# Attention layer on eight cores: key and value projections in 64-row halves, the sources' norm folded into weights, and x read transposed

## The chip, the cores and the metric

The kernel runs on the 8 cores of one Trainium2 chip, one program on all, with 512 of the 4096 target rows on each. The metric is the device time of the slowest core in microseconds. One execution was profiled on the slowest of its cores, core 5.

## The reference

One graph-attention layer, D = 512, 8 heads of 64, 4096 sources (`x`) and 4096 targets (`h_target`), then a residual norm with `x`:

```python
hs = layer_norm(h_source, ln1_scale, ln1_bias)   # sources: x
ht = layer_norm(h_target, ln1_scale, ln1_bias)
...
q = (ht @ Wq + bq).reshape(T, H, HD) / jnp.sqrt(jnp.float32(HD))
k = (hs @ Wk + bk).reshape(S, H, HD)
v = (hs @ Wv + bv).reshape(S, H, HD)
logits = jnp.einsum('thd,shd->hts', q, k)
logits = jnp.where(edge_mask[None] != 0, logits, NEG)
probs = jax.nn.softmax(logits, axis=-1)
ctx = jnp.einsum('hts,shd->thd', probs, v).reshape(T, D)
attn = ctx @ Wo + bo
...
ht = layer_norm(ht + attn, ln2_scale, ln2_bias)
ff = jax.nn.gelu(ht @ W1) @ W2
return ht + ff        # then layernorm(x + this)
```

`nodemask` (all ones in these inputs) masks sources and targets. `edge_mask` is `adj`, transposed on the host for each core's targets.

## The kernel before

Every core computes keys and values of all 4096 sources and attends its 512 targets to them. Sources come in 8 chunks of 512 (**periods** 0 to 7). A period has 16 **units**: for each of 4 pairs of heads (m), the 4 tiles of 128 sources (j). Work is written out engine by engine, with semaphores, in `attempt`; the lists of `plan` say which extra work stands beside which unit on PE.

- **Scores** (L1001, tile `s_ps`): for both heads of the pair, three fp32r products (high x high, low x high, high x low, since every fp32 operand is kept as a high and a low fp32r part), each over 64 rows of the array. The two heads use the two row halves.
- **exp** on ACT (L573; L577 in halves) with the pair's shift as bias, **mask** on DVE (L703), **sums** of probabilities on DVE (L720), and two units later the **products** with v (L1012, fp32, two column halves of 64, tile `acc_ps`).
- **Projections** (L986, `project`): a task is one 128-wide block of keys ("K", chunk, m) or one tile of values ("V", chunk, tile) or queries ("Q", m): 12 matmuls of 128 rows and 512 columns. ACT copies the high part of the result (L513, L518), DVE makes the low part of a key (L682). Between the two units of a pair stands one whole task.
- **The sources' norm**: rows of `x` are loaded (L335), DVE takes statistics (L629, L634), GpSimd the inverse deviation (L429), ACT normalises (L500), GpSimd or DVE multiplies by the norm's scale (L434, L665), DVE adds its bias (L657), PE turns the tile (L966), ACT and DVE split it into `zt` high and low (L510, L676).
- In period 0 each pair of heads takes its **shift**, the largest score of its first unit: DVE reduces (L692), PE turns the maxima (L1019), DVE reduces again (L694, L696), and ACT's first exponential of the pair waits for it.
- **After period 7**: denominators, the product with Wo (L1053), norm, and the feed-forward part (L1115, L1125). A second block repeats everything in a careful form when a flag says that a denominator was out of range.

SP issues every load in program order; a load whose buffer is still in use holds all loads behind it. The opening before the first scores makes V of chunk 0, the normalised targets, Q0 to Q2 and K(0,0).

## Time and profile before

| what | value |
|---|---|
| median of 3 runs | 645.71 us (645.10 to 647.78) |
| profiled execution, as timed | 647.64 us |
| its span, core 5 | 645.8 us |
| spans of the other cores | 640.8 to 643.3 us |
| mean granted TensorE clock, core 5 / others | 0.959 / 0.967 to 0.975 |
| PE / DVE / ACT / POOL busy | 587.6 / 518.8 / 279.3 / 154.0 us |
| HBM read / written | 32.79 / 1.05 MB |

PE is TensorE's matmuls, PEld its weight loads, DVE VectorE, ACT ScalarE, POOL GpSimd, SP the engine that issues the loads. Busy time is the union of an engine's instructions; a matmul lasts longer (some 0.39 us) than the distance to the next one, so starts tell its cost better than durations. The granted clock is a share of full speed: 1.00 is 2.4 GHz, 0.5 is 1.2 GHz.

### The profile page before, as it was taken

How to read it: one execution, taken by the hardware profiler on the slowest of the kernel's cores; microseconds unless marked ns; L12 is line 12 of the kernel's file. 1: busy time of each engine (PE TensorE's matmuls, PEld its weight loads, DVE VectorE, ACT ScalarE, POOL GpSimd, SP SyncE). 2: the span in 40 equal slices, each digit the busy share in tenths (PEclk: the TensorE clock that was granted, in tenths of full speed). 3: DMA queues.
4: the chain of work that ended last, by engine and by line, in shares of the span. 5: the costliest groups of instructions: out<-in, count | busy, mean ns of one | idle time of the engine just before them, and what ended most of it. 6: DMA issues, size and time to landing. Idle time of an engine off the chain costs nothing.

```text
span 645.8 us, 7923 instructions; the slowest of 8 cores (640.8 to 645.8 us)
## 1 busy us (share of the span) xinstructions
PE 587.6 (91%) x2829; PEld 361.6 (56%) x2829; DVE 518.8 (80%) x671; ACT 279.3 (43%) x357; POOL 154.0 (24%) x104
## 2 busy tenths in 40 slices
PE   1879789799899999999999999999999995999992
PEld 0657444455555565555655555555555454888872
DVE  4896978689999999999999999988897728334344
ACT  3433453255445445444454454444444531433320
POOL 1653401122123322223222232100000022544421
PEclk9779989799999999999999999999999897999997
DMA  7700213200110021020011001002004930000001
GB/s 196 261 1 32 65 34 60 71 18 32 50 50 17 17 83 32 17 82 17 18 55 59 18 17 65 1 1 99 1 1 133 322 131 1 2 0 1 1 0 70
DMA packets 15966, 34.42 MB, mean 53 GB/s; under 512 B 1456, under 2 KB 1456, under 8 KB 15920
## 3 DMA queue, kind: packets, MB, share of 16 engines
q1 hardware_dynamic: 15920, 33.85, 16.7%
q8 instruction: 24, 0.39, 0.3%
q14 instruction: 22, 0.18, 0.1%
HBM read 32.79 MB, written 1.05 MB: 52 GB/s over the span
## 4 chain that ended last, share of the span: by engine, by line
PE 74%; DVE 11%; issue 7%; ACT 3%; POOL 2%; DMA 1%; SPq 0%; POOLq 0%; DVEq 0%; ACTq 0%
PE w_ps L986 23%; PE acc_ps L1012 17%; PE s_ps L1001 16%; PE acc_ps L1115 6%; DVE prob L703 3%; PE s_ps L1125 2%; PE acc_ps L1125 2%; PE acc_ps L986 2%; PE w_ps L966 2%; DMA rows<-in_ln_bias 1%; PE w_ps L1026 1%; DVE stats L629 1%; PE acc_ps L1053 1%; DVE sums L720 1%; ACT prob L573 1%
## 5 line engine op out<-in xcount | busy, mean ns | idle before, releaser
L703 DVE TENSOR_TENSOR prob<-prob,edge 128x1024 f32<-128x1024 f32 x128 | 163.0, 1273 | 23.9 <-ACT prob L573 17.4
L573 ACT ACTIVATE prob<-s_ps,top 128x1024 f32<-128x1024 f32 x115 | 128.3, 1116 | 117.5 <-PE s_ps L1001 92.6
L720 DVE TENSOR_TENSOR sums<-sums,prob 128x1024 f32<-128x1024 f32 x120 | 148.9, 1241 | 4.2
L1001 PE MATMUL s_ps<-q,kst 64*128 64x512 f32 x768 | 125.4, 432 | 5.0 <-ACT prob L573 3.5
L1012 PE MATMUL acc_ps<-prob,v 128*64 128x512 f32 x512 | 127.9, 622 | 0.0
L429 POOL TENSOR_TENSOR rstd<-var_e,minus_half 128x1 f32<-128x1 f32 x44 | 46.5, 1059 | 298.5 <-DVE var_e L636 298.5
L1001 PEld LDWEIGHTS s_ps<-q,kst 64*128 64x128 f32 x768 | 63.1, 186 | 79.2 <-issue 42.5
L986 PE MATMUL w_ps<-zt,wkv 128*128 128x512 f32 x372 | 95.6, 405 | 0.7 <-DVE q L682 0.5
L986 PE MATMUL w_ps<-wkv,zt 128*128 128x512 f32 x336 | 84.7, 401 | 0.0
L986 PEld LDWEIGHTS w_ps<-zt,wkv 128*128 128x128 f32 x372 | 68.2, 191 | 25.0 <-issue 9.2
L468 POOL TENSOR_TENSOR w<-w_raw,w 128x1024 fp32r<-128x1024 f32 x16 | 38.3, 2394 | 155.4 <-ACT w L597 155.4
L986 PEld LDWEIGHTS w_ps<-wkv,zt 128*128 128x128 f32 x336 | 60.9, 188 | 22.1 <-issue 10.2
L1012 PEld LDWEIGHTS acc_ps<-prob,v 128*64 128x64 f32 x512 | 32.1, 140 | 63.0 <-issue 55.5
L914 DVE TENSOR_TENSOR q<-prob,q 128x512 fp32r<-128x512 f32 x16 | 28.2, 1766 | 47.2 <-ACT q L617 47.2
L434 POOL TENSOR_TENSOR z<-z,rows 128x512 f32<-128x512 f32 x30 | 56.1, 1875 | 12.1 <-ACT z L500 12.1
L1115 PE MATMUL acc_ps<-q,w 128*128 128x512 f32 (+1 forms) x216 | 48.0, 376 | 3.4 <-DVE q L676 3.4
L1115 PEld LDWEIGHTS acc_ps<-q,w 128*128 128x128 f32 x216 | 38.8, 199 | 10.5 <-DVE q L676 4.0
L513 ACT ACTIVATE kst<-w_ps,cols 128x512 fp32r<-128x512 f32 x31 | 21.4, 690 | 48.9 <-PE w_ps L986 48.9
L518 ACT COPY v<-w_ps 128x512 f32<-128x512 f32 x28 | 16.4, 587 | 48.1 <-PE w_ps L986 48.1
L597 ACT CAST w<-w_raw 128x1024 fp32r<-128x1024 f32 x16 | 16.7, 1052 | 42.8 <-PE s_ps L1125 41.6
L966 PE MATMUL w_ps<-ident,z 128*128 128x128 f32 x112 | 18.3, 289 | 16.5 <-DVE z L657 12.4
L500 ACT ACTIVATE z<-z,shift_m,rstd_m 128x512 f32<-128x512 f32 x32 | 25.8, 819 | 10.6 <-DVE shift_m L649 10.5
(111 smaller groups left out, 520.0 us busy)
## 6 DMA issues: line engine op xcount, KB each, us to landing
z<-in_x SPq DMA_DIRECT2D x32, 256.0 KB, 2.6
adj<-in_adj_t SPq DMA_DIRECT2D x16, 512.0 KB, 3.9
w_raw<-in_w SPq DMA_DIRECT2D x4, 2048.0 KB, 20.3
v<-in_Wv SPq DMA_DIRECT2D x2, 512.0 KB, 9.8
ht<-in_h_target SPq DMA_DIRECT2D x4, 256.0 KB, 8.9
sums<-in_Wq SPq DMA_DIRECT2D x2, 512.0 KB, 10.0
...
```

Source lines behind the costliest of these rows:

```text
L429: pool.tensor_tensor(rstd[:, n % 2, tile], var_e[:, n % 2, tile], mem["minus_half"][:, tile], ALU.pow).then_inc(rstd_ok, 1)
L434: pool.tensor_tensor(rows[:, q], rows[:, q], scale1, ALU.mult).then_inc(z_scaled, 1)
L468: pool.tensor_tensor(w12[:, f % WR, 1], raw(f), w12[:, f % WR, 0].bitcast(F32), ALU.subtract).then_inc(f_lo_ok, 1)
L573: act.activation(prob[:, u % PR], s_ps[:], ACT.Exp, bias=top[:, 2, m:m + 1], scale=QSCALE).then_inc(exp_ok, 2)
L703: dve.tensor_tensor(prob[:, u % PR], prob[:, u % PR], edge[:, p % 2, j].unsqueeze(1).broadcast_to([P, 2, T]), ALU.mult).then_inc(prob_ok, 1)
L720: dve.tensor_tensor(sums[:, m], first, prob[:, u % PR], ALU.add).then_inc(added, 1)
L914: dve.tensor_tensor(g_lo[:, f % GR], g32[:, f % 2], g_hi[:, f % GR].bitcast(F32), ALU.subtract).then_inc(g_lo_ok, 1)
L966: last = pe.transpose(result[:, k * P:(k + 1) * P], rows[:, q, k * P:(k + 1) * P], ident[:])
L986: last = pe.matmul(result, x, y, start=(k == 0 and i == 0), stop=(k == KT - 1 and i == 2))
L1001: last = pe.matmul(s_ps[:, h], kst[rows, m, b, j * P:(j + 1) * P], q[rows, m], start=(i == 0), stop=(i == 2))
L1012: last = pe.matmul(acc_ps[rows, m], v_sb[:, p % 2, j, m * P + h * HD:m * P + (h + 1) * HD], prob[:, u % PR, h], start=((p, j) == (FIRST, 0 ...
L1115: last = pe.matmul(up_bank(f)[:, targets], w12[:, f % WR, b, cols], h2t[a][:, k, targets], start=(k == 0 and i == 0), stop=(k == KT - 1 an ...
```

## The change

The fast path becomes a function of its own, `fast`, with its own order (`fast_plan`) and buffers (`fast_regions`); the careful path stays as it was. If any entry of `nodemask` isn't 1, the flag is set and the careful path runs, so the fast one has no node mask.

1. **Norm folded.** With r = 1/std and m = mean of a source row, hs @ W = r * (x @ (scale * W) - m * colsum(scale * W) + std * (bias @ W)) (and bk beside the last term). Wk and Wv are multiplied by the norm's scale while they are split (L1637 on ACT). The last two terms are one more product per task, over 64 rows of the array (`rank_product`, L2124): `rank_w` holds the column sums and bias terms (made once by `rank_sums`, fp32, L2168), `rank_x` holds -m and std of 512 sources as rows. The factor r goes into the exponential's scale for keys (L1733) and into the copy of v (L1690).
2. **x twice.** Rows of `x` are still loaded for statistics (two buffers, L1421), and `x` transposed on the host is loaded straight into the layout that the projections need (L1426); ACT and DVE split it (`x_hi` L1646, `x_lo`). PE turns no x.
3. **The statistics as rows.** -m and std, high and low, are columns over partitions (`x_cols`, 128 x 16). They go to HBM (`cols_out` L1443), come back as 4 rows of 512 in one load of single elements (`rows_in` L1452) and are copied to three more partition groups (`rows_again` L1458); ACT makes `rank_x` of them (`rank_rows` L1666).
4. **Key and value at once.** `project_both` runs a key task and a value task in one loop of 24 slots; in each slot one of them has the upper 64 rows, the other the lower 64 (L2151), in part 1 the other way round. A part of 12 slots stands between the two units of a pair, in period 0 both parts in one pair.
5. Targets come first in the opening, V of chunk 0 is made in period 0, and Q3 in the opening.

PE in a steady period. What stood here before, per pair of units: scores, 12 full matmuls of one task, in every second pair four transposes of x (`w_ps<-ident,z`), scores, products:

```order
151 L986 MATMUL w_ps<-wkv,zt 128x512 x12
152 L966 MATMUL w_ps<-ident,z 128x128 x4
153 L1001 MATMUL s_ps<-q,kst 128x512 x6
154 L1012 MATMUL acc_ps<-prob,v 64x512 x4
155 L1001 MATMUL s_ps<-q,kst 128x512 x6
156 L986 MATMUL w_ps<-zt,wkv 128x512 x12
157 L1001 MATMUL s_ps<-q,kst 128x512 x6
158 L1012 MATMUL acc_ps<-prob,v 64x512 x4
159 L1001 MATMUL s_ps<-q,kst 128x512 x6
```

The end of a part 1 now; 24 single rows of L2151, alternating between value and key, stand ahead of L2124 (`f_` marks the tiles of `fast`):

```order
443 L2151 MATMUL f_w_ps<-f_zt,f_wkv 128x512
444 L2151 MATMUL f_w_ps<-f_wkv,f_zt 128x512
445 L2124 MATMUL f_w_ps<-f_rank_w,f_rank_x 128x512
446 L2124 MATMUL f_w_ps<-f_rank_x,f_rank_w 128x512
447 L2184 MATMUL f_s_ps<-f_q,f_kst 128x512 x6
448 L2195 MATMUL f_acc_ps<-f_prob,f_v 64x512 x4
449 L2184 MATMUL f_s_ps<-f_q,f_kst 128x512 x6
450 L2151 MATMUL f_w_ps<-f_zt,f_wkv 128x512
```

The transposes are gone, the 12 slots are pairs, and every second pair of units ends its projection with the two rank products.

ACT in period 0, units 13 to 16 (L1733 is the exponential, L1684 and L1690 the copies of a key and a value task, L1666 `rank_rows`):

```order
55 L1646 CAST f_zt<-f_xt 128x4x128
56 L1733 ACTIVATE f_prob<-f_s_ps,f_top,f_x_scale 128x1024 x2
57 L1684 CAST f_kst<-f_w_ps 128x512
58 L1690 ACTIVATE f_v<-f_w_ps,f_x_rstd 128x512
59 L1666 CAST f_rank_x<-f_rows 128x512
60 L1733 ACTIVATE f_prob<-f_s_ps,f_top,f_x_scale 128x1024 x3
```

The copy of the rank rows, which waits for the last of the four small loads, stands ahead of the exponential of unit 16; in steady periods it stands 7 units after the columns are made, here 2.

SP in the opening, now:

```order
1 L1462 DMA f_ht<-in_h_target 128x512 x4
2 L1463 DMA f_cols<-in_cols 128x20
3 L1434 DMA f_rows<-in_ln_scale 128x512
4 L1434 DMA f_rows<-in_ln_bias 128x512
5 L1439 DMA f_sums<-in_Wq 128x2x512 x2
6 L1421 DMA f_z<-in_x 128x512 x2
7 L1470 DMA f_rows<-in_bk_row 1x512
8 L1421 DMA f_z<-in_x 128x512 x2
9 L1426 DMA f_xt<-in_xt 128x4x128 x4
10 L1439 DMA f_sums<-in_Wk 128x2x512 x2
```

Before, two tiles of x came first, then the norm's rows, Wv, two more tiles of x, the targets, Wq and Wk. Now the third and fourth tile of x (row 8) wait for DVE's statistics of the first two.

The core of the diff:

```diff
+def fast_plan():
...
+    first = ((("V", 0, 0), ("V", 0, 1)), (("K", 0, 1), ("V", 0, 2)), (("K", 0, 2), ("V", 0, 3)), (),
+             (("K", 0, 3), ("V", 1, 0)), (("K", 1, 0), ("V", 1, 1)), (("K", 1, 1), ("V", 1, 2)), (("K", 1, 2), ("V", 1, 3)))
+    for pair, both in enumerate(first):
+        if both:
+            fill[2 * pair] = (both, (0, 1))
+    for p in range(1, NC - 1):
+        for m in range(PAIRS):
+            both = (("K", p, PAIRS - 1) if m == 0 else ("K", p + 1, m - 1), ("V", p + 1, m))
+            u = UNITS * p + QT * m
+            fill[u], fill[u + 2] = (both, (0,)), (both, (1,))
+    fill[UNITS * (NC - 1)] = ((("K", NC - 1, PAIRS - 1),), (0, 1))
+    for u in sorted(fill):
+        both, parts = fill[u]
+        if 1 in parts:
...
+    def moment_tiles(u):
+        p, at = u // UNITS, u % UNITS
+        if p == 0:
+            return [(2, at - 6)] if 6 <= at < 6 + QT else []
+        return [(p + 2, at)] if p + 2 < NC and at < QT else []
...
+    def rank_due(u):
+        p, at = u // UNITS, u % UNITS
+        if p == 0:
+            return {7: [1], 15: [2]}.get(at, [])
+        return [p + 2] if p + 2 < NC and at == 13 else []
...
+        def load_x(c, q):
+            i = QT * c + q
+            if i >= HEAD_X:
+                sp.wait_ge(x_stats_ok, i - HEAD_X + 1)
+            sp.dma_start(z[:, i % HEAD_X], x_rows[c, q]).then_inc(z_in[i % HEAD_X], 16)
...
+        def load_xt(c, q):
+            if c > 0:
+                sp.wait_ge(x_lo_ok, QT * (c - 1) + q + 1)
+            sp.dma_start(xt[:, :, q * P:(q + 1) * P], xt_cols[c, q]).then_inc(xt_in[q], 16)
...
+        def cols_out(c):
+            sp.wait_ge(x_cols_ok, 2 * (c + 1))
+            sp.dma_start(scr_cols[c % 2], x_cols[:].rearrange("p r q -> p (r q)").bitcast(F32)).then_inc(rank_dma, 16)
...
+        def rows_in(c):
+            if c == 0:
+                sp.wait_ge(ident_ok, 7)
+            else:
+                sp.wait_ge(rank_x_ok, c)
+            sp.wait_ge(rank_dma, 80 * c + 16)
+            with nc.allow_non_contiguous_dma(reason="columns of statistics become rows"):
+                sp.dma_start(rank_raw[0:4].rearrange("r (q p) -> r q p", q=QT),
+                             scr_cols[c % 2].rearrange("p (r q) -> r q p", r=4)).then_inc(rank_dma, 16)
...
+        def rows_again(c):
+            sp.wait_ge(rank_dma, 80 * c + 32)
+            for at in (32, 64, 96):
+                sp.dma_start(rank_raw[at:at + 4], rank_raw[0:4]).then_inc(rank_dma, 16)
...
+        def x_hi(c, q):
+            act.wait_ge(xt_in[q], 16 * (c + 1))
+            if c > 1:
+                wait_filled(act, ("K", c - 2, PAIRS - 1))
+            cols = slice(q * P, (q + 1) * P)
+            act.copy(zt[c % 2][0][:, :, cols], xt[:, :, cols]).then_inc(x_hi_ok, 1)
...
+        def rank_rows(c):
+            act.wait_ge(rank_dma, 80 * (c + 1))
+            if c > 1:
+                wait_filled(act, ("K", c - 2, PAIRS - 1))
+            act.copy(rank_x[:, c % 2], rank_raw).then_inc(rank_x_ok, 1)
...
+        def x_lo(c, q):
+            dve.wait_ge(x_hi_ok, QT * c + q + 1)
+            hi, lo = zt[c % 2]
+            cols = slice(q * P, (q + 1) * P)
+            dve.tensor_tensor(lo[:, :, cols], xt[:, :, cols], hi[:, :, cols].bitcast(F32), ALU.subtract).then_inc(x_lo_ok, 1)
...
+        def rank_product(task):
+            c, i = task[1:]
+            cols = slice(i * P, (i + 1) * P)
+            pe.wait_ge(rank_x_ok, c + 1)
+            pe.wait_ge(rank_w_ok, 2 if task[0] == "V" else 1)
+            if task[0] == "V":
+                x, y = rank_x[UPPER, c % 2, cols], rank_w[UPPER]
+            else:
+                x, y = rank_w[LOWER, cols], rank_x[LOWER, c % 2]
+            pe.matmul(task_bank(task), x, y, start=False, stop=True).then_inc(filled, 1)
...
+        def project_both(both, part):
+            if part == 0:
+                for task in both:
+                    free_bank(task)
+                    wait_operands(task)
+            else:
+                pe.wait_ge(halves, place[both[-1]] + 1 - first_both + (both[0] != ("V", 0, 0)))
+            for k in range(KT):
+                for i, (a, b) in enumerate(((0, 0), (1, 0), (0, 1))):
+                    for n, task in enumerate(both):
+                        x, y = product(task, (UPPER, LOWER)[(n + part) % 2], k, a, b)
+                        last = pe.matmul(task_bank(task), x, y, start=((part, k, i) == (0, 0, 0)), stop=False)
+                        if (k, i) == (KT - 1, 2) and (part == 0 or task == ("V", 0, 0)):
+                            last.then_inc(halves, 1)
+            if part == 1:
+                for task in reversed(both):
+                    if task == ("V", 0, 0):
+                        pe.wait_ge(halves, 3)
+                    rank_product(task)
...
+        def rank_sums(i):
+            w_raw = (wk_raw, wv_raw)[i]
+            for half in range(2):
+                pe.wait_ge(w_in[1 + i][half], 16)
+            pe.wait_ge(rank_cols_ok, 10)
+            pe.wait_ge(cols_in, 32)
+            for k in range(KT):
+                last = pe.matmul(rank_ps[i], rank_cols[:, k], w_raw[:, k], start=(k == 0), stop=(k == KT - 1 and i == 1))
+            if i == 0:
+                last = pe.matmul(rank_ps[i], bk_at, bk_row, start=False, stop=True)
+            last.then_inc(rank_sum_ok, 1)
...
+        for u in range(0, len(units), 2):
+            scores(u)
+            if u == 0:
+                rank_sums(1)
+            both, parts = fill.get(u, ((), ()))
+            if len(both) == 1:
+                project(both[0])
+            elif both:
+                for part in parts:
+                    if u not in apart or part == 0:
+                        project_both(both, part)
+                    if units[u][0] == 0 and units[u][2] == 0 and part == 0:
+                        turn_tops(units[u][1])
+            if u in after:
+                (denominators if after[u][0] == "D" else spread_inverse)(after[u][1])
+            scores(u + 1)
+            if u in apart:
+                project_both(both, 1)
+            for v in (u - 2, u - 1):
+                if v >= 0:
+                    products(v)
+            if u == len(units) - 4:
...
 def program(nc, io):
...
-        mem = regions(ctx, nc)
         scr["out_of_range"] = ctx.enter_context(nc.sbuf_tensor("out_of_range", [1, 1], I32))
-        with nc.Block() as block:
-            engines = attempt(nc, io, scr, mem, careful=False)
+        with ExitStack() as first, nc.Block() as block:
+            engines = fast(nc, io, scr, fast_regions(first, nc))
...
+    shared["xt"] = a["x"].T
```

## Rows read from the trace of the kernel before

Busy rows of a window give, for its stretch, the length, each engine's busy time with its count of instructions (PE, PEld, DVE, ACT, POOL), the granted clock, the DMA share and GB/s.

**Rows 1.** Page, busy time, share of the span and instructions of each engine.
```profile
PE 587.6 (91%) x2829; PEld 361.6 (56%) x2829; DVE 518.8 (80%) x671; ACT 279.3 (43%) x357; POOL 154.0 (24%) x104
```

**Rows 2.** Windows: periods 0, 1, one of the four steady ones, and 6.
```profile
57.60:133.40 75.80, 63.51 (x291) 35.61 (x290) 60.03 (x89) 31.76 (x41) 14.01 (x11) 0.91 0.21 53
133.40:189.90 56.50, 54.63 (x273) 31.01 (x274) 55.20 (x69) 27.52 (x32) 13.30 (x8) 1.00 0.11 38
...
299.10:353.60 54.50, 54.50 (x274) 31.04 (x272) 53.26 (x66) 27.32 (x32) 13.01 (x8) 1.00 0.12 39
...
408.20:461.80 53.60, 53.60 (x266) 30.06 (x264) 47.52 (x47) 23.95 (x26) 0.91 (x1) 1.00 0.09 31
```

**Rows 3.** Cores: the shortest span.
```profile
core 7: 640.8 us, clock 0.975
```

**Rows 4.** Timeline, PE and ACT, a steady pair: start us, us, instruction, count.
```profile
299.13 0.96 PE L1001 MATMUL s_ps<-q,kst 64*128 64x512 f32 x6
300.03 3.00 PE L986 MATMUL w_ps<-zt,wkv 128*128 128x512 f32 x12
302.96 0.97 PE L1001 MATMUL s_ps<-q,kst 64*128 64x512 f32 x6
...
303.07 0.69 ACT L513 ACTIVATE kst<-w_ps,cols 128x512 fp32r<-128x512 f32 x1 [1.70 <-PE w_ps L986]
...
303.86 1.94 PE L1012 MATMUL acc_ps<-prob,v 128*64 128x512 f32 x8
305.73 0.96 PE L1001 MATMUL s_ps<-q,kst 64*128 64x512 f32 x6
```

**Rows 5.** Timeline, PE and ACT, the end of the opening.
```profile
43.67 5.46 PE L986 MATMUL acc_ps<-zt,wq 128*128 128x512 f32 x12 [1.45 <-ACT zt L510]
...
52.12 2.88 PE L986 MATMUL acc_ps<-zt,wq 128*128 128x512 f32 x12
54.84 2.88 PE L986 MATMUL w_ps<-zt,wq 128*128 128x512 f32 x12
57.65 0.97 PE L1001 MATMUL s_ps<-q,kst 64*128 64x512 f32 x6
...
61.87 1.12 ACT L573 ACTIVATE prob<-s_ps,top 128x1024 f32<-128x1024 f32 x1 [3.42 <-PE w_ps L986]
```

**Rows 6.** DVE by line and shape, steady period; the last row: period 0. Busy, mean ns.
```profile
L703 DVE TENSOR_TENSOR prob<-prob,edge 128x1024 f32<-128x1024 f32 x16 | 20.4, 1274 | 0.3 <-issue 0.3
L657 DVE SCALAR_TENSOR_TENSOR z<-rows,nm,z 128x512 f32<-128x512 f32 x4 | 3.0, 745 | 0.0
L629 DVE BATCH_NORM_STATS2 stats<-z 128x6 f32<-128x512 f32 x4 | 2.7, 685 | 0.0
L676 DVE TENSOR_TENSOR zt<-w_ps,zt 128x512 fp32r<-128x512 f32 x4 | 2.7, 682 | 0.0
L634 DVE BATCH_NORM_AGGREGATE mv<-stats 128x2 f32<-128x6 f32 x4 | 0.7, 182 | 0.1
...
L703 DVE TENSOR_TENSOR prob<-prob,edge 128x1024 f32<-128x1024 f32 x16 | 19.6, 1224 | 8.0 <-ACT prob L573 6.9 <-ACT prob L577 1.1
```

**Rows 7.** Page, costliest groups: ACT's exponential and plain copy.
```profile
L573 ACT ACTIVATE prob<-s_ps,top 128x1024 f32<-128x1024 f32 x115 | 128.3, 1116 | 117.5 <-PE s_ps L1001 92.6
...
...
L518 ACT COPY v<-w_ps 128x512 f32<-128x512 f32 x28 | 16.4, 587 | 48.1 <-PE w_ps L986 48.1
```

**Rows 8.** Timeline, DVE, the first use of the norm's rows.
```profile
10.53 0.69 DVE L665 TENSOR_TENSOR z<-z,rows 128x512 f32<-128x512 f32 x1 [2.96 <-DMA rows<-in_ln_bias]
```

**Rows 9.** DMA: a queue of the page; two issues, KB each, us to landing.
```profile
q1 hardware_dynamic: 15920, 33.85, 16.7%
...
z<-in_x SPq DMA_DIRECT2D x32, 256.0 KB, 2.6
...
nm_i<-in_nodemask SPq DMA_DIRECT2D x1, 18.0 KB, 3.6
```

**Rows 10.** Groups by line and shape: fp32 matmuls, two instructions for each.
```profile
L1053 PE MATMUL acc_ps<-z,sums 128*128 128x512 f32 x16 | 7.8, 612 | 0.0
```

More of the change, by code:

```diff
@@ new lines, in fast_regions, with sb, in_turn @@
+def fast_regions(ctx, nc):
+    mem = {}
+    def sb(name, shape, dt=F32, stack=ctx):
+        mem[name] = stack.enter_context(nc.sbuf_tensor("f_" + name, shape, dt))
+    def in_turn(first, then):
+        with ExitStack() as stack:
+            for args in first:
+                sb(*args, stack=stack)
+        for args in then:
+            sb(*args)
+    in_turn([("wkv", [P, 4, KT, D], F32R)], [("w12_raw0", [P, FT // 2, 2 * D])])
+    in_turn([("zt", [P, 2, 2, KT, CH], F32R)], [("w12_raw1", [P, FT // 2, 2 * D])])
+    in_turn([("wq", [P, 2, KT, D], F32R)], [("prob", [P, PR, 2, T])])
+    in_turn([("kst", [P, PAIRS, 2, CH], F32R), ("v", [P, 2, QT, D])], [("w12", [P, WR, 2, 2 * D], F32R)])
+    in_turn([("q", [P, 2, PAIRS, T], F32R), ("tq", [P, 2, KT, T], F32R)], [("hg", [P, 2, H, T], F32R)])
+    sb("xt", [P, KT, CH])
+    sb("z", [P, HEAD_X, D])
+    sb("edge", [P, 2, QT, T], U8)
+    sb("adj", [P, QT // 2, T], I32)
+    sb("sums", [P, PAIRS, 2, T])
+    sb("ht", [P, QT, D])
+    sb("rows", [P, 5, D])
+    sb("rank_w", [P, D], F32R)
+    sb("rank_x", [P, 2, CH], F32R)
+    sb("ident", [P, P])
+    sb("ones", [P, HD])
+    sb("cols", [P, 5, KT])
+    sb("nm_i", [P, ST + QT], I32)
+    sb("nm", [P, ST + QT])
+    sb("stats", [P, QT, 6])
+    sb("mv", [P, 2, QT, 2])
+    sb("var_e", [P, QT])
+    sb("rstd", [P, QT])
+    sb("minus_half", [P, QT])
+    sb("x_stats", [P, HEAD_X, 6])
+    sb("x_mv", [P, QT, 2])
+    sb("x_var", [P, QT])
+    sb("x_rstd", [P, 3, QT])
+    sb("x_scale", [P, 3, QT])
+    sb("x_std", [P, QT])
+    sb("x_cols", [P, 4, QT], F32R)
+    sb("top", [P, 4, PAIRS])
+    sb("den", [P, 2, PAIRS, QT, 2])
+    sb("worst", [P, 4])
+    sb("out_of_range_f", [1, 1])
+    sb("warm", [P, 1])
+    for name, shape in (("acc_ps", [P, PAIRS, T]), ("s_ps", [P, 2, T]), ("w_ps", [P, 2, CH])):
+        mem[name] = ctx.enter_context(nc.psum_tensor("f_" + name, shape, F32))
+    return mem
@@ L1176, in _ @@
                 engines["tensor"](pe)
-        with nc.Block() as block:
-            again = attempt(nc, io, scr, mem, careful=True)
+        with ExitStack() as second, nc.Block() as block:
+            again = attempt(nc, io, scr, regions(second, nc), careful=True)
             def if_out_of_range(eng, work):
```

869 lines of the change are left out of this document (857 added, 12 removed).

## The prediction

> **What bounds the kernel now.** Core 5 is profiled: span 645.8 us, 647.64 us as timed; the median of the three runs is 645.71, 1.9 below. The durations below are this execution's, and the sum of differences is carried to the median at the end. The page's busy row comes first: PE is at 91%, DVE at 80% [rows 1]. A share of the whole span hides the stages, so next the windows, cut where a period begins (a period is one chunk of 512 sources, 16 units) [rows 2]. Period 0 lasts 75.8 us, period 1 56.5, the four steady ones 54.5 to 54.7, period 6 53.6. In a steady period PE is busy for all 54.5 us and DVE for 53.3. Both are full. A change pays only if it relieves both, and this one does. Core 7 is 5 us shorter [rows 3]; core 5 lost that in period 0, where its granted clock was 0.91.
>
> The PE rows of one pair of units [rows 4] give the unit of account. Start to start: scores 0.90, a projection of 12 matmuls 2.93, scores 0.90, the products of two units 1.87; together 6.60. Twelve full matmuls that follow twelve of their shape take 2.72 [rows 5] (the starts at 52.12 and 54.84), 0.227 each. So in a steady pair each projection pays 2.93 - 2.72 = 0.21 us more, where the array goes from 64-row to 128-row work; scores pay it too, and (0.90 - 0.21) / 3 = 0.23 us is one slot of two 64-row matmuls that run side by side.
>
> **PE in a steady period.** Projections become 64-row pairs: 12 slots of 0.235 (I take the dearer end) = 2.82 instead of 2.72. Two of four shape changes go, those on either side of the projection. A pair of units then takes scores 0.80, projection 2.82, scores 0.79, products 1.87: 6.28. Every second pair has one rank slot more: 6.52. The 16 transposes of x go: 54.5 - 8 x 6.60 = 1.7 us a period. Eight pairs: 51.2 us. The same rows of x are read twice now, by row and transposed; DMA is busy for 0.12 of a steady period [rows 2], and its queue is a period ahead, so that is hidden.
>
> **DVE in a steady period.** The four additions of the norm's bias, 0.745 each, go [rows 6], and most of the small scale instructions. Statistics (0.69 + 0.18) stay. The low part of x is a subtraction like that of the transposed x, 0.68. The key's low part is a plain subtraction, 0.68 for 0.74. GpSimd's multiplications by the norm's scale go; beside them masks average 1.274 us, while in period 0, with the fewest of them, they average 1.224 [rows 6], so 32 large instructions gain about 1.6. From 53.3 DVE falls to about 47. That is under 51.2, so PE stays the bound.
>
> **ACT's new place in the chain.** The pair that ends a projection now hands ACT both the key and value copies ahead of the next exponential. The last matmul of the projection of rows 4 started near 302.65 and ACT's copy at 303.07, 0.42 later [rows 4]; here it starts at 3.63 in the pair. Then come the key copy (0.59 [rows 7]), the value copy with its scale (0.69, as that copy with a bias [rows 4]), and in units 6 and 10 the copy of x (0.59). Copies start 0.1 apart less than they last. The exponential (1.12, 1.20 with a scale) ends at 6.3, or 6.85 with x. PE wants its successor at 6.52: 0.33 lost twice a period. **Steady period: 51.9.** Bounds for this loss are 0 (other work covers it) and 0.6 in all eight pairs, 5 us.
>
> Sums: period 1 56.6 to 51.9, -4.7; periods 2 to 5, -2.8 and three times -2.6, -10.6; period 6 (no x work) 53.7 to 51.2, -2.5. Period 7 has one projection, left at full rows: nothing. The end drops a few mask instructions: -0.3. Together **-18.1**.
>
> **The opening** works against it (Q0 to Q3 are the query projections, K00 the first key projection). (1) The layer norm of the targets comes first. Its bias row landed at 10.5 [rows 8] behind 0.5 MB; now 1 MB is ahead: 12.1. (2) Four tiles at 0.75 + 0.75 + 0.87 + small ones, then half of Wq's low part and four takes of 0.68: targets are ready at 26, where the first query projection began at 43.7 [rows 5]. (3) SP's queue waits: x tiles 2 and 3 need a buffer that DVE frees only after that. Loads take 2.6 [rows 9], so statistics end at 31.4; behind them in the queue come x transposed (33) and Wk (38). (4) The low parts of x end at 35, the columns of statistics at 36.3; out to HBM 2.1 to 2.6: 39. Then **one load of 2048 single elements**, X us; then three copies over partitions, 3.3, and a copy by ACT, 0.6. (5) PE: Q0 26 to 31.2 (12 matmuls, mostly at half clock, took 5.46 before [rows 5]), Q1 to 34; Q2 waits until ACT, behind x, has taken Q0: 40. The fp32 sums (5 at 7.8 / 8 = 0.97 [rows 10]) to 44.8, Q3 47.5, K00 50.3. (6) ACT takes K00 at 51.5, then scales both halves of Wv, 53.9; DVE makes V's low half (1.5) and only then takes K00: 56.1. First scores at 56.2, against 57.65.
>
> **X** has no row. From below: any load, 2.6. From above: packets of 2 KB, 16.7% of 16 engines' span over 15920 packets = 0.108 us on one engine [rows 9], 2048 packets on 16 engines: 13.8. The node mask's 128 small packets landed in 3.6 us behind two x tiles [rows 9], at most 1.0 more than an x tile alone, so packets of few bytes are cheap. I take 6. Then the rank row is there at 49, 1.3 before K00 wants it.
>
> **Period 0.** After the first scores PE does V's fp32 sums (61) and 12 slots before it turns the maxima; exp 0 starts at 65.2, before 61.9 [rows 5]. PE's work up to the next period: 16 scores at 0.69 (11.0), seven projected pairs of 25 slots (5.9 each, 41), seven products (13.1), four turns of the maxima with the wait for the first half (0.9 each), fp32 sums 3.9: 72.6. Waits: 3.1 around exp 0, 1.4 in unit 6, which has no projection, 1.5 where DVE brings the maxima of unit 8 late, 2.6 for exponentials behind two copies. Period 1 could start at 56.2 + 81.2 = 137.4. But ACT stands before exp 16 until the rank row of chunk 2 is there: its columns are done at 131.6 (DVE, unit 13); 2.2 + X + 1.1 + 2.0 + 0.6 gives 143.5, then exp 1.2. PE's scores 17 wait for it, 3.7 late: 141.1, before 133.4. **+7.7.** All of it at the full clock; PE idles less than before. At 0.91 it would be 6 more.
>
> **Sum:** 647.6 - 18.1 + 7.7 = 637.2 for the profiled execution; the median lies 1.9 below: 635.3. I predict **635**.
>
> A rule speaks against the element load. The Trainium skill, "DMA: Bandwidth & Descriptors", has a strided last dimension become one descriptor per element (Rules for kernel authors), and a DMA use no more engines than divide its slowest dimensions (Why a DMA increments its semaphore by 16 and not by 1), four here; at its floor of about 10.5 ns a packet, an estimate is 5.4 us plus a load's fixed part, near my X.
>
> **Rivals.**
> A, the sum: 635, own range 627 to 643. Chance 0.55.
> B, **the opening is not longer.** For: it has fewer projections, no transposes of x and less GpSimd work beside DVE; the waits counted in period 0 may overlap. Against: SP's queue stands behind DVE. Without the +7.7: 627.6, and with a period of 51.2: 624. Chance 0.17.
> C, **the ends of pairs bind more.** DVE's buffers or ACT's two copies hold PE 0.2 more in each of 48 pairs: 635 + 9.6 = 645. For: DVE must take the key before the bank is used again, with 0.75 us to spare. Against: DVE's load is 47 of 52. Chance 0.12.
> D, **slower: the element load decides.** With the packets' 2 KB price X is 13.8. The first scores come 7.8 - 1.3 = 6.5 later, exp 16 another 7.8: 649.6. From X = 12 on the change loses (each us counts twice). If four engines alone share them at that price, 512 packets are 55 us, and much more is lost. For: the wait has ACT, and behind it everything. Against: the node mask. Chance 0.13.
> E, **the change does not do what it says:** the two 64-row halves don't run side by side. Twelve slots of 0.23 come on top in each of 62 halves: 635 + 171, over 800. Against: scores do exactly this at 0.23 a pair. Chance 0.03.
>
> **The numbers.** A measurement tells about 0.5% (3.2 us) from no change: 642.5 to 648.9 is the same. A and B are faster, 0.72; C is the same, 0.12; D and E slower, 0.16. The range, 620 to 651, holds A, B, C and most of D; it leaves out E, a load far slower than 2 KB packets, and an opening shorter than before by more than 4.
>
> **What would show it.** Steady periods of 51.9 between first scores (54.5 before), pairs of projection matmuls 0.23 to 0.24 apart, and no 0.2 us gap between scores and projection. DVE near 47 us busy per period. First scores at 56; ACT waiting for a DMA before exp 16, with period 1 starting at 141. The forecast is wrong in its mechanism if slots of the projection exceed 0.25, and in its size if the element load lands in over 10 us or if PE stands for DVE in steady periods.

## The result and the profile after

The kernel is slower: **698.12 us** median of 10 runs (694.24 to 750.04) against 646.09 before (10 runs, 644.74 to 697.88), ratio **1.078 [1.076, 1.081]**, where 635 (620 to 651) was forecast. Executions in which part of the chip ran at a lower clock than the rest are left out of the ratios and of the medians below; without them the change gives 696.4. Traces are compared on core 0 throughout; core 0 of the kernel before spanned 641.1 us, here 694.7.

The page after, busy rows, packets and the chain:

```profile
PE 585.8 (84%) x3527; PEld 378.4 (54%) x3527; DVE 470.0 (68%) x570; ACT 274.2 (39%) x362; POOL 75.8 (11%) x62
...
DMA packets 50629, 43.24 MB, mean 62 GB/s; under 512 B 19633, under 2 KB 36017, under 8 KB 50578
...
PE f_w_ps L2151 17%; PE f_acc_ps L2195 12%; PE f_s_ps L2184 10%; DMA f_rows<-scr_cols 8%; PE f_acc_ps L2298 7%; DMA f_adj<-in_adj_t 4%; DVE f_prob L1888 3%; PE f_acc_ps L2308 3%; PE f_s_ps L2308 3%; DMA scr_cols<-f_x_cols 2%; DVE f_sums L1909 2%; ACT f_prob L1733 1%; SPq L1458 1%; PE f_w_ps L2209 1%; PE f_acc_ps L2236 1%
```

The rows of a busy window give PE, PEld, DVE, ACT and POOL, then the granted clock, the DMA share and GB/s, as [rows 2] do. PE and DVE do no more work than before [rows 1], DVE 49 us less; PE's share falls from 91% to 84%. The chain says what the kernel waits for: the load of single elements (`f_rows<-scr_cols`) holds 8% of the span, the adjacency loads 4%. The windows of periods 0, 1, 2 and 6, on core 0:

```profile
64.50:159.20 94.70, 78.55 (x514) 49.99 (x514) 55.56 (x79) 33.74 (x47) 2.40 (x2) 0.89 0.28 60
159.20:227.10 67.90, 55.58 (x362) 33.70 (x360) 47.97 (x57) 26.92 (x33) 1.01 (x1) 0.90 0.29 64
227.10:285.40 58.30, 52.77 (x362) 32.66 (x360) 47.50 (x55) 26.47 (x33) 1.91 (x1) 0.94 0.23 55
...
458.60:509.10 50.50, 50.50 (x362) 32.02 (x360) 42.72 (x38) 23.54 (x25) 0.00 (x0) 1.00 0.10 32
```

Period 6, which loads no x and turns no statistics, lasts 50.5, 3.2 less than before. Period 2 lasts 58.3: PE idles for 5.5 of it, and the granted clock is 0.94. On core 0, from before to after: first scores at 53.9 and 64.5 (+10.6), period 0 74.3 and 94.7 (+20.4), period 1 +11.3, periods 2 to 5 together +13.3, period 6 -3.2, the rest +1.4.

What stands in the way in period 1: SP's timeline with DVE's first row after its wait, the waits for the whole span (us, times, longest), and two steps of the chain (start, us):

```profile
197.85 0.33 SPq L1443 DMA_DIRECT2D scr_cols<-f_x_cols  x1
200.52 0.65 SPq L1452 DMA_DIRECT2D f_rows<-scr_cols  x1
201.21 4.93 SPq L1426 DMA_DIRECT2D f_xt<-in_xt  x1
209.94 1.86 SPq L1458 DMA_DIRECT2D f_rows<-f_rows  x3
211.85 0.44 SPq L1431 DMA_DIRECT2D f_adj<-in_adj_t  x1
...
215.83 0.69 DVE L1868 TENSOR_SCALAR f_edge<-f_adj 128x1024 uint8<-128x1024 int32 x1 [7.81 <-DMA f_adj<-in_adj_t]
```

```profile
DVE f_edge L1868 <- DMA f_adj<-in_adj_t: 51.7, 6, 10.2
...
ACT f_rank_x L1666 <- DMA f_rows<-f_rows: 11.4, 4, 9.2
```

```profile
200.52 9.41 DMA f_rows<-scr_cols
211.85 3.96 DMA f_adj<-in_adj_t
```

The element load takes 9.41 us. SP waits for it at L1458, since the copies need its data, and the adjacency of the next period, behind them in program order, is issued at 211.85 and lands at 215.81. DVE has stood for it for 7.8 us, and with DVE the masks, the products and the exponentials. The adjacency has one buffer, which DVE frees at 202.0 and wants full again at 208.0; a load of 3.96 would fit between, if it were issued at once. This comes back in every period from 1 to 5. The sixth of the waits, 10.2, is in period 0 and has another cause, shown below.

### The profile page after: what moved, and what is told of

Read it like the earlier page. It is cut to its first block, busy times and chain, and to the rows that moved or that the text cites. A ratio compares the mean times of both kernels' runs of the same rounds, so it can differ in the third digit from the quotient of the medians.

```text
span 694.7 us, 9263 instructions; the slowest of 8 cores (681.8 to 694.7 us)
## 1 busy us (share of the span) xinstructions
PE 585.8 (84%) x3527; PEld 378.4 (54%) x3527; DVE 470.0 (68%) x570; ACT 274.2 (39%) x362; POOL 75.8 (11%) x62
## 4 chain that ended last, share of the span: by engine, by line
PE 56%; DMA 15%; DVE 8%; issue 4%; ACT 4%; SPq 2%; ACTq 0%; POOLq 0%; POOL 0%; DVEq 0%
PE f_w_ps L2151 17%; PE f_acc_ps L2195 12%; PE f_s_ps L2184 10%; DMA f_rows<-scr_cols 8%; PE f_acc_ps L2298 7%; DMA f_adj<-in_adj_t 4%; DVE f_prob L1888 3%; PE f_acc_ps L2308 3%; PE f_s_ps L2308 3%; DMA scr_cols<-f_x_cols 2%; DVE f_sums L1909 2%; ACT f_prob L1733 1%; SPq L1458 1%; PE f_w_ps L2209 1%; PE f_acc_ps L2236 1%
## 5 line engine op out<-in xcount | busy, mean ns | idle before, releaser
L1733 ACT ACTIVATE f_prob<-f_s_ps,f_top,f_x_scale 128x1024 f32<-128x1024 f32 x114 | 137.7, 1208 | 176.8 <-PE f_s_ps L2184 146.8
L2151 PE MATMUL f_w_ps<-f_zt,f_wkv 64*128 64x512 f32 x720 | 182.2, 401 | 9.8 <-DVE f_kst L1861 9.8
L2151 PE MATMUL f_w_ps<-f_wkv,f_zt 64*128 64x512 f32 x768 | 188.3, 400 | 0.0
L1888 DVE TENSOR_TENSOR f_prob<-f_prob,f_edge 128x1024 f32<-128x1024 f32 x128 | 156.2, 1220 | 46.5 <-ACT f_prob L1733 35.4
L2195 PE MATMUL f_acc_ps<-f_prob,f_v 128*64 128x512 f32 x512 | 136.6, 654 | 20.5 <-DVE f_prob L1888 20.5
L2151 PEld LDWEIGHTS f_w_ps<-f_zt,f_wkv 64*128 64x128 f32 x720 | 138.1, 192 | 27.7 <-DVE f_kst L1861 10.5
L1909 DVE TENSOR_TENSOR f_sums<-f_sums,f_prob 128x1024 f32<-128x1024 f32 x120 | 147.0, 1225 | 4.2
L2151 PEld LDWEIGHTS f_w_ps<-f_wkv,f_zt 64*128 64x128 f32 x768 | 142.5, 192 | 12.0 <-issue 0.8
L2184 PE MATMUL f_s_ps<-f_q,f_kst 64*128 64x512 f32 x768 | 124.1, 427 | 29.0 <-ACT f_prob L1733 16.4
L2184 PEld LDWEIGHTS f_s_ps<-f_q,f_kst 64*128 64x128 f32 x768 | 71.7, 193 | 96.8 <-ACT f_prob L1733 30.1
L1868 DVE TENSOR_SCALAR f_edge<-f_adj 128x1024 uint8<-128x1024 int32 x16 | 11.7, 732 | 51.7 <-DMA f_adj<-in_adj_t 51.7
L1684 ACT CAST f_kst<-f_w_ps 128x512 fp32r<-128x512 f32 x32 | 18.8, 588 | 51.8 <-PE f_w_ps L2124 51.8
L1758 ACT CAST f_w<-f_w_raw 128x1024 fp32r<-128x1024 f32 x16 | 16.7, 1048 | 42.8 <-PE f_s_ps L2308 41.6
## 6 DMA issues: line engine op xcount, KB each, us to landing
f_sums<-in_Wq SPq DMA_DIRECT2D x2, 512.0 KB, 10.4
```

The costliest lines, as they stand in the source:

```text
L1733: act.activation(prob[:, u % PR], s_ps[:], ACT.Exp, bias=top[:, 3, m:m + 1], scale=scale).then_inc(exp_ok, 2)
L1888: dve.tensor_tensor(prob[:, u % PR], prob[:, u % PR], edge[:, p % 2, j].unsqueeze(1).broadcast_to([P, 2, T]), ALU.mult).then_inc(prob_ok, 1)
L1909: dve.tensor_tensor(sums[:, m], first, prob[:, u % PR], ALU.add).then_inc(added, 1)
L2151: last = pe.matmul(task_bank(task), x, y, start=((part, k, i) == (0, 0, 0)), stop=False)
L2184: last = pe.matmul(s_ps[:, h], kst[rows, m, b, j * P:(j + 1) * P], q[rows, m], start=(i == 0), stop=(i == 2))
L2195: last = pe.matmul(acc_ps[rows, m], v_sb[:, p % 2, j, m * P + h * HD:m * P + (h + 1) * HD], prob[:, u % PR, h], start=((p, j) == (0, 0)), ...
```

## Experiments

Each kernel is the changed one with the edit named. The kernel before gave 646.3 beside the first four, 647.2 beside the next four (one execution each), 645.5 beside g1, g2 and g3, and 645.9 beside g4. e1_adj, f1_turned and f2_early rest on two executions each; those of e1_adj gave 676.5 and 684.1. Period lengths are core 0's; its windows are cut some 0.2 ahead of the first row of scores, so that "first scores" reads 64.5 where the row has 64.74.

| kernel | us | first scores | period 0 | period 1 | period 2 | period 6 |
|---|---|---|---|---|---|---|
| before | 646 | 53.9 | 74.3 | 56.6 | 54.7 | 53.7 |
| the change | 696.4 | 64.5 | 94.7 | 67.9 | 58.3 | 50.5 |
| e1_adj | 680.3 | 63.0 | 94.9 | 62.2 | 54.7 | 51.0 |
| e2_p0 | 691.3 | 62.2 | 83.8 | 65.4 | 58.0 | 50.5 |
| e3_both | 665.7 | 64.1 | 84.2 | 60.9 | 54.1 | 51.0 |
| e4_contig | 646.4 | 62.9 | 83.3 | 52.7 | 51.7 | 50.5 |
| f1_turned | 767.2 | 72.6 | 89.6 | 79.2 | 69.2 | 50.5 |
| f2_early | 759.4 | 68.1 | 89.7 | 81.7 | 64.4 | 50.5 |
| f3_full | 777.5 | 72.5 | 93.3 | 79.6 | 72.3 | 54.7 |
| f4_load | 768.9 | 72.5 | 95.9 | 80.7 | 65.7 | 50.5 |
| g1_pe | 648.0 | 63.6 | 84.6 | 51.9 | 51.9 | 50.5 |
| g2_pe_early | 640.0 | 56.0 | 86.1 | 51.9 | 51.9 | 50.5 |
| g3_full | 672.6 | 63.5 | 89.2 | 55.9 | 55.9 | 54.7 |
| g4_pe_only | 654.8 | 63.9 | 94.8 | 52.0 | 51.9 | 50.5 |

**SP's order, apart and together.** e1_adj puts the adjacency load ahead of the three copies in the period loop:

```diff
+            if p + 1 < NC:
+                load_adj(p + 1, 1)
             if p + 2 < NC:
                 rows_again(p + 2)
-            if p + 1 < NC:
-                load_adj(p + 1, 1)
```

> Edit: in SP's loop over periods the second adjacency load of the next period goes ahead of the three copies (rows_again) that wait for the single-element load. Theory 1, the adjacency load stood behind that wait and DVE's edges of unit 10 waited for it (51.7 us in six waits in the changed kernel, some 8 in each of periods 1 to 5): these waits fall to under 1 us each, periods 2 to 5 shrink from about 57.9 to 52, period 1 by some 6, the kernel from 698 to 665-675. Rival, the pairs of units are held by ACT's two copies and DVE's key copy in any case: the wait moves to another row, periods stay over 56, and the kernel gains under 8 us.

e2_p0 puts two adjacency loads and chunk 2's statistics ahead of the final norm's rows in period 0, and ACT's copy of chunk 2's rank rows two units later:

```diff
-        sp.wait_ge(rank_w_ok, 2)
-        for i, n in enumerate(("bo", "ln2_scale", "ln2_bias")):
-            load_rows(n, 2 + i, ln2_in)
         load_adj(1, 1)
         load_adj(2, 0)
         cols_out(2)
         rows_in(2)
         rows_again(2)
+        sp.wait_ge(rank_w_ok, 2)
+        for i, n in enumerate(("bo", "ln2_scale", "ln2_bias")):
+            load_rows(n, 2 + i, ln2_in)
```

> Edit, period 0 only: the adjacency load of period 1 goes ahead of the final norm's three row loads, and ACT's copy of chunk 2's rank rows goes from unit 15 to unit 17. Theory 1: DVE's 10 us wait in unit 10 and ACT's 9 us wait in unit 15 both go, periods 0 and 1 together shrink by 12 to 20 us, the kernel to 678-686. Rival, period 0 is bound by PE and DVE work and these waits cover other work: under 5 us.

e3_both has both edits, with the work whole.

> Edit: both edits together. Theory 1: the gains add, 645 to 660, periods 1 to 5 at 51 to 53 us. If the two edits remove the same wait, the sum is clearly less than the two gains. Rival: stays over 685.

On the slowest core e1 gave 16 us, e2 5, both 31. By the mean span of the eight cores it is 16, 8 and 29 (686.6 falls to 670.3, 678.3 and 657.2): the two gains add, with some 5 us on top that no run explains. All three expected more: e1 and e2 end 5 us above their ranges, e3 6 above its own. In e1 steady periods still last 53 to 55 and DVE still waits 33.8 us for adjacency, where under 1 us each time was expected. SP and the chain of e1, period 1:

```profile
199.54 0.66 SPq L1452 DMA_DIRECT2D f_rows<-scr_cols  x1
200.25 4.90 SPq L1426 DMA_DIRECT2D f_xt<-in_xt  x1
205.19 0.51 SPq L1431 DMA_DIRECT2D f_adj<-in_adj_t  x1
209.18 1.86 SPq L1458 DMA_DIRECT2D f_rows<-f_rows  x3
```

```profile
205.19 5.90 DMA f_adj<-in_adj_t
```

The adjacency load is now issued 5.7 us after the element load, where it was 11.3, and takes 5.90 where it took 3.96. It is out of SP's wait for the elements, but two costs of theirs are left. SP needs 4.90 us to issue the load of x that stands right behind them (0.44 for the next one of its kind), and only then comes to the adjacency; and the adjacency's data are late by 1.9. That a transfer's data wait behind the elements agrees with the Trainium skill, "DMA: Bandwidth & Descriptors" (Queues, rings and completion order): what one engine issues shares one ring on each DMA engine, and each consumes its descriptors in ring order.

**No single elements.** e4_contig is e3_both with the load's source read in contiguous runs, so it leaves out the turn of the statistics into rows:

```diff
-                             scr_cols[c % 2].rearrange("p (r q) -> r q p", r=4)).then_inc(rank_dma, 16)
+                             scr_cols[c % 2].rearrange("(r q a) b -> r q (a b)", r=4, q=QT)).then_inc(rank_dma, 16)
```

> Edit on top of both: the load of statistics as rows reads the same 8 KB in contiguous runs of 512 B instead of 2048 single elements, so it leaves out the turn of the statistics into rows (the rank rows hold other entries). Theory 2, the time from issue to landing of that load (about 9 us in the changed kernel) delays the first scores, since the x tiles of chunk 1 queue behind it: landing in 2 to 3 us, first scores 5 to 7 us earlier, the kernel 5 to 9 us under the one with both edits. Rival, the single elements cost little and the wait was for the Wv load beside it: no change beyond 2 us.

SP of e4_contig, period 2:

```profile
231.10 0.27 SPq L1454 DMA_DIRECT2D f_rows<-scr_cols  x1
231.42 0.39 SPq L1428 DMA_DIRECT2D f_xt<-in_xt  x1
231.85 0.50 SPq L1433 DMA_DIRECT2D f_adj<-in_adj_t  x1
```

It is 19 us less than e3_both, where 5 to 9 was expected. SP issues the load of x in 0.39 where it took 4.9, and the adjacency 0.75 after the load of rows. Steady periods last 51.7, and DVE waits for adjacency no more in these. The opening did not get the expected 5 to 7 us shorter (62.9 against 64.1): something else set the first scores.

**The turn on the way out.** f1_turned is e3_both with the single elements on the side of the write to HBM, and a contiguous load; f2_early adds DVE's earlier take of the first keys, f4_load is the turned write alone on the changed kernel, f3_full has f1's write and full 128-row projections.

```diff
-            sp.dma_start(scr_cols[c % 2], x_cols[:].rearrange("p r q -> p (r q)").bitcast(F32)).then_inc(rank_dma, 16)
+            with nc.allow_non_contiguous_dma(reason="columns of statistics become rows"):
+                sp.dma_start(scr_cols[c % 2].rearrange("p n -> (p n)").rearrange("(n p) -> p n", p=P),
+                             x_cols[:].rearrange("p r q -> p (r q)").bitcast(F32)).then_inc(rank_dma, 16)
...
```

> Edit on top of both order edits: the statistics are turned on their way out (128 rows of 16 single elements each, written to HBM) and come back as 4 contiguous rows, so the 2048 single elements are spread over the DMA's 128-row side; the result is the reference's. Theory 3, the single elements are slow because a load with 4 rows uses few engines: the way out and back takes under 6 us instead of 11, and the kernel is as fast as the one with contiguous runs, 643 to 650. Rival, single elements cost the same however they are spread: the write then takes 9 us and more, and the kernel stays at 660 to 668.

> Edit on top of f1_turned: in the opening DVE takes K00 right after the statistics of the first two tiles of chunk 1, ahead of the third and fourth tile, the edges and V's low part. Theory 4, these held the first scores (PE waited 8.8 us for DVE's key copy): first scores 5 to 8 us earlier, the kernel 4 to 8 us shorter. Rival, what follows (V's weights, maxima) is late anyway and the first exponential stays at 75: under 2 us.

> Edit on top of f1_turned: the two parts of a key-value pair are done as two whole tasks of 12 full 128-row matmuls each, every one with its own rank product; nothing else changes. Theory of the prediction, two changes of array shape at 0.21 us go with the 64-row pairs: periods 2 to 6 get 2.5 to 4 us longer (51.7 to 54-56) and the kernel 18 to 27 us. Rival, the change's steady gain comes from the transposes alone: periods within 1 us, the kernel within 5 us.

> Edit to the changed kernel alone, orders untouched: the statistics turned on the way out as in f1_turned. Theory 1 and 3: the adjacency load of a period leaves some 6 us earlier, DVE's waits for it fall from about 8 to 1 to 3 us a period, the kernel from 698 to 655-672. Rival (the orders are the cause, whatever the load costs): over 685.

All four are 63 to 81 us slower than the change. The chain of f1_turned, one period:

```profile
274.35 15.27 DMA scr_cols<-f_x_cols
...
290.43 8.12 DMA f_adj<-in_adj_t
```

The write of 2048 single elements takes 15.27 us (11.6 to 16.1 in other periods), against 9.41 for the load of as many, and the adjacency, now issued behind it, is later than ever: 77.6 us of waits. Theory 3, that spreading the elements over 128 rows makes them quick, fell. Its rival, that they cost the same however they are spread, fell too: as a write they are dearer, and the kernel lies 99 us above the rival's range. Of f4_load the rival's range (over 685) held, but not for the rival's reason. Two things are to be had from these runs all the same: f2's first scores came 4.5 us before f1's, so DVE's order bears on the opening; and f3's period 6, which has no such write, is 4.2 longer than f1's. f3 in total is 10 above f1, where 18 to 27 was expected.

**The turn on PE.** g1_pe is e3_both without any of the five small transfers: GpSimd spreads the 16 columns over a zeroed tile, PE turns it with four fp32 transposes into a bank that the value task has just left, and ACT copies the bank into the rank rows. The work is whole. g4_pe_only does the same in the order of the changed kernel, so that the round trip through HBM is all that it takes away: the columns' way out, the element load, the three copies, and with them ACT's wait for the copies.

```diff
+        def spread_cols(c):
+            pool.wait_ge(x_cols_ok, 2 * (c + 1))
+            if c > 0:
+                wait_filled(pool, ("R", c - 1))
+            for at in range(4):
+                last = pool.tensor_copy(rank_raw.rearrange("p (q k r) -> p k q r", q=QT, k=4)[:, at, :, 0:4],
+                                        x_cols[:].rearrange("p r q -> p q r").bitcast(F32))
+            last.then_inc(x_rep_ok, 1)
...
+        def turn_cols(task):
+            pe.wait_ge(x_rep_ok, task[1] + 1)
+            result = free_bank(task)
+            for q in range(QT):
+                last = pe.transpose(result[:, q * P:(q + 1) * P], rank_raw[:, q * P:(q + 1) * P], ident[:])
+            last.then_inc(filled, 1)
```

> The order of e3_both, and the statistics turned into rows by the tensor engine: gpsimd spreads the 16 columns over 128, four fp32 transposes of 128x128 write them into a free bank, scalar's copy rounds them into the rank rows; the single-element load, the columns' way out and the three copies are gone, and the work is whole. Theory 1 (all that e4_contig gained came from the element load's absence, and nothing else stands in the way): steady periods on core 0 as in e4_contig, 51.7 us, plus the turn: four transposes took 1.05 us in the opening of the changed kernel, so 52.2 to 52.8; total 645 to 652. Theory 2 (the queue still limits: the adjacency load is late by its own place): steady 54 to 56, total 657 to 668. Theory 3 (the turn in the middle of the stream costs more than its columns, since scalar's copy of it delays an exponential and the bank): steady over 53.5 with DVE not waiting for f_adj. First scores of core 0 at 62 to 63 in theory 1, as DVE's order sets them and not the rank rows.

> The changed kernel in its own order, with the one part of g1_pe that turns the statistics on the tensor engine in place of their way out, the single-element load and the three copies; the work is whole. The order of the rest of the queue is the changed kernel's, with the final norm's rows ahead of two adjacency loads in period 0. Theory 1 (the single-element load and what waits for it is the whole of the loss outside the opening, and the queue's order needs no mending once it is gone): 646 to 652, steady periods 51.9, period 0 at 84 to 87 on core 0, as in g1_pe. Theory 2 (the final norm's rows hold the adjacency loads too, with or without the element load): period 0 at 90 or more, total 653 to 662.

g1_pe came to 648.0, ratio to before 1.004 [1.001, 1.006], with steady periods of 51.9: theory 1, and 0.3 under its period. g4_pe_only came to 654.8: the round trip and what waited for it are 41.6 us of the change (the element load by itself was taken out only in e4_contig). In its period 0 theory 2 held (94.8). There the final norm's rows stand ahead of an adjacency load in SP's order; the changed kernel, SP, DVE, and the load's step in its chain:

```profile
107.48 14.38 SPq L1421 DMA_DIRECT2D f_z<-in_x  x4
121.90 0.43 SPq L1434 DMA_DIRECT2D f_rows<-in_bo  x1
122.38 0.43 SPq L1434 DMA_DIRECT2D f_rows<-in_ln_scale  x1
122.85 0.43 SPq L1434 DMA_DIRECT2D f_rows<-in_ln_bias  x1
...
134.37 0.69 DVE L1868 TENSOR_SCALAR f_edge<-f_adj 128x1024 uint8<-128x1024 int32 x1 [10.18 <-DMA f_adj<-in_adj_t]
```

```profile
123.33 11.02 DMA f_adj<-in_adj_t
```

and g1_pe, where it goes first:

```profile
120.95 3.84 DMA f_adj<-in_adj_t
```

Behind 0.75 MB of rows the load takes 11.02, ahead of them 3.84. DVE has the adjacency 9.6 us earlier. 10 to 11 us is the difference of period 0 between e1 and e3, and between g4 and g1.

**DVE's order in the opening.** g2_pe_early is g1_pe with the take of the first keys moved up:

```diff
-        for q in range(QT):
+        for q in range(2):
             moments_of_x(1, q)
+        take(("K", 0, 0))
+        for q in range(2, QT):
+            moments_of_x(1, q)
         edges(0, 0)
         weights_lo(dve, "V", 1)
-        take(("K", 0, 0))
```

> g1_pe, and DVE takes the first keys' low part ahead of the statistics of chunk 1's tiles 2 and 3, edges(0, 0) and V's low part. Theory 1 (DVE's order sets the first scores): first scores of core 0 4 to 6 us earlier than in g1_pe, at 57 to 59; period 0 ends 2 to 5 us earlier; total 640 to 648, at or below the kernel before (646). Rival (what moves behind the take is late next: chunk 1's statistics and the first mask): first scores earlier, but the end of period 0 within 1 us of g1_pe's, total the same.

What stood there in the changed kernel, timeline:

```profile
54.96 1.15 SPq L1421 DMA_DIRECT2D f_z<-in_x  x2
...
56.01 0.59 ACT L1684 CAST f_kst<-f_w_ps 128x512 fp32r<-128x512 f32 x1 [0.85 <-PE f_w_ps L2124]
...
59.74 0.69 DVE L1814 BATCH_NORM_STATS2 f_x_stats<-f_z 128x6 f32<-128x512 f32 x1 [3.78 <-DMA f_z<-in_x]
...
61.37 1.39 DVE L1868 TENSOR_SCALAR f_edge<-f_adj 128x1024 uint8<-128x1024 int32 x1
62.69 1.40 DVE L1622 SCALAR_TENSOR_TENSOR f_wkv<-f_v,f_cols,f_wkv 128x512 fp32r<-128x512 f32 x2
...
64.01 0.68 DVE L1861 TENSOR_TENSOR f_kst<-f_w_ps,f_kst 128x512 fp32r<-128x512 f32 x1
64.74 1.65 PE L2184 MATMUL f_s_ps<-f_q,f_kst 64*128 64x512 f32 x6 [8.77 <-DVE f_kst L1861]
```

The key's high part is ready at 56.6; DVE stands 3.78 us for tiles of chunk 1, does their statistics, an edge tile and half of V's low part, and takes the key at 64.01. In g2_pe_early it takes it at 55.47 and the first scores start at 56.21. The kernel came to **640.0, ratio to before 0.991 [0.987, 0.995]**: the fastest of all, and 0.9% faster than the kernel before. First scores come 7.6 us before g1_pe's, more than the 4 to 6 expected, and period 1 starts 6.1 earlier. Its windows, periods 0, 1, 2 and 6:

```profile
56.00:142.10 86.10, 75.54 (x522) 48.55 (x522) 61.12 (x86) 36.19 (x52) 10.35 (x12) 0.98 0.33 86
142.10:194.00 51.90, 51.26 (x366) 32.10 (x364) 47.65 (x56) 26.32 (x32) 4.96 (x5) 1.00 0.21 62
194.00:245.90 51.90, 51.26 (x366) 32.18 (x364) 47.94 (x54) 26.45 (x33) 4.96 (x5) 1.00 0.21 62
401.60:452.10 50.50, 50.50 (x362) 32.25 (x360) 42.74 (x38) 23.62 (x25) 0.00 (x0) 1.00 0.11 32
```

**The price of the 64-row pairs.** g3_full is e4_contig (so without the turn of the statistics) with one whole task of 128 rows after another, each with its rank product:

```diff
         def project_both(both, part):
+            project(both[part])
+            return
```

> e4_contig (the turn of the statistics into rows left out, so that the rank rows hold other numbers) with each projection's 12 products over all 128 rows and a rank product each, one task after the other, in place of the two halves side by side. It prices the 64-row pairs with no queue in the way. Theory 1 (the halves run side by side and save the step of a whole task, as the 4.2 us of the undisturbed period 6 of f3_full say): steady periods of core 0 at 51.7 + 3 to 4.5 = 54.7 to 56.2, period 6 at 54 to 55, total 668 to 680 with the 12 pairs of tasks in periods 0 to 5. Rival (the halves save only where the queue leaves PE waiting, or ACT or DVE covers it): steady 51.7 to 53, total 647 to 655.

672.6, steady periods 55.9 and period 6 54.7, against 51.7 and 50.5 in e4_contig: the halves save 4.2 us in every one of these periods. PE at the start of period 6, first g3_full, then the changed kernel (of whose 24 rows of L2151 the first two stand here; they start in twos, 0.227 apart):

```profile
432.56 0.96 PE L2188 MATMUL f_s_ps<-f_q,f_kst 64*128 64x512 f32 x6
433.45 3.01 PE L2135 MATMUL f_w_ps<-f_zt,f_wkv 128*128 128x512 f32 x12
436.39 0.49 PE L2126 MATMUL f_w_ps<-f_rank_x,f_rank_w 64*128 64x512 f32 x1
436.40 1.19 PE L2188 MATMUL f_s_ps<-f_q,f_kst 64*128 64x512 f32 x6
437.52 1.94 PE L2199 MATMUL f_acc_ps<-f_prob,f_v 128*64 128x512 f32 x8
```

```profile
458.82 0.96 PE L2184 MATMUL f_s_ps<-f_q,f_kst 64*128 64x512 f32 x6
459.62 0.39 PE L2151 MATMUL f_w_ps<-f_wkv,f_zt 64*128 64x512 f32 x1
459.63 0.39 PE L2151 MATMUL f_w_ps<-f_zt,f_wkv 64*128 64x512 f32 x1
...
462.35 0.84 PE L2184 MATMUL f_s_ps<-f_q,f_kst 64*128 64x512 f32 x6
463.12 1.94 PE L2195 MATMUL f_acc_ps<-f_prob,f_v 128*64 128x512 f32 x8
464.99 0.98 PE L2184 MATMUL f_s_ps<-f_q,f_kst 64*128 64x512 f32 x6
```

A pair of units, from its first scores to the next pair's, is 6.83 there and 6.17 here: 3.84 against 3.53 up to the second scores, and these 1.12 against 0.77. Every second pair of the change has a rank slot more, so that its mean is 50.5 / 8 = 6.31, against 54.7 / 8 = 6.84. Not all of the 0.53 is the shape: g3_full has a rank slot in every pair, the change in every second. By an estimate from these rows (a slot of 0.23 against a mean of 0.14) that is 0.1, which leaves 0.4 a pair for the fewer changes between 64-row and 128-row work; 0.32 was forecast (6.60 to 6.28).

## Why the prediction was wrong

**The step that failed** is in "PE in a steady period": "its queue is a period ahead, so that is hidden". It was said of the second reading of x. The transfers that stand in the same queue were never walked through: three copies that wait for the element load, and behind them the adjacency load of the next period, which is not a period ahead, because its single buffer comes free only 6 us before it is wanted (202.0 and 208.0 in period 1). The text on the order of SP dealt with the opening alone. The whole round trip, with ACT's wait for it, costs 41.6 us (g4_pe_only). Two parts were seen apart: SP's wait for the elements (e1_adj, 16 us), and what remains when the adjacency stands ahead of that wait but still behind the elements (e4_contig against e3_both, 19 us); of this the traces show SP's slow issue behind the elements and the late data.

**X** was taken as 6 between 2.6 and 13.8; it is 9.41 in the row above. The estimate with the Trainium skill's floor a packet ("DMA: Bandwidth & Descriptors", Bandwidth) was 5.4 us plus a load's fixed part; with 2.6 for that part [rows 9] it is 8.0, nearer than mine, but "near my X" was too kind to 6. The page has that floor for a whole transfer of 64 packets, and to let each of four engines run at it was the prediction's own reading; in the trace the elements' packets of a load start over 5.3 to 6.5 us in most periods. The larger fault was how often X counts. Rival D had it decide ("the element load decides") and counted it twice, with a break-even at X = 12. It counts in each of periods 0 to 5, so that at 9.4 the change already loses 50 us, 41.6 of them by the round trip. D had the right cause at the wrong place: ACT's wait is 11.4 us in all, DVE's for adjacency 51.7.

**ACT's wait for chunk 2's rows** was put at 3.7 late on PE; ACT stood 9.17 for them (its L1666 at 168.03), and most of it fell into period 1, whose first scores do not wait for it while the next ones do. With the adjacency stall of the same period it made period 1 67.9 and not 51.9.

**Period 0** was to last 84.9 (56.2 to 141.1). It lasted 94.7: the final norm's rows ahead of the adjacency load (10 us), another place of SP's order that I had not read. Without that and without the element load it lasts 84.6 in g1_pe.

**The opening:** first scores forecast at 56.2, measured at 64.7. ACT's copy of K00 was forecast at 51.5 and ended at 56.6. Step (6) then gave DVE only V's low half ahead of the take. Chunk 1's statistics with their wait for a load and the edge tile were left out, 7 us. e4_contig and g1_pe show that it was not the element load: without it the first scores stay at 62.9 and 63.6, and with DVE's order changed they are at 56.0. That this is the forecast's time is luck: the key is ready 4 us later there than forecast, and DVE takes it without V's low half ahead.

**The clock** was taken as full; it was 0.89 in period 0, 0.90 in period 1 and 0.94 in period 2, at its lower level of 1.2 GHz for 3 to 14 us at a time, each time while PE stood or after it. PE is busy for 52.77 in period 2 against 50.60 in e4_contig's, with the same 362 matmuls at 1.00: 2.2 of that period's 6.6 us over e4_contig's are the clock's.

**What held:** slots 0.227 apart (0.235 taken), period 6 at 50.5 (51.2), DVE near 47 (47.5 in period 2), the benefit of fewer shape changes (g3_full); neither rival C nor E was seen. A steady period without the element load lasts 51.7 in e4_contig and, with the whole work, 51.9 in g1_pe; forecast 51.9. In g2_pe_early first scores, period 1's start and period 6 fall at 56.0, 142.1 and 50.5, against 56.2, 141.1 and 51.2. It is the nearest to the kernel that the sum described, at 640.0 for 635: the terms of the steady periods were right, the ones of the queue were not. Nor were those of the opening and period 0 as good as these times look. The sum started from core 5, whose first scores came 3.5 us after core 0's. From the trace of core 0 before to that of g2_pe_early, the opening and period 0 grow by 13.8 (7.7 forecast) and all that follows shrinks by 20.0 (18.1 forecast): 6.2 less in all, where the sum has 10.4. The cores also lie further apart: the time of the slowest is 6.5 above the mean span of the eight cores in g2_pe_early and 3.2 in the kernel before. Why, no run shows.
